# Graph attention with a binary layer: the adjacency's bf16 copies in 104 small pieces over both attention layers

## What was changed

Each attention layer now makes half of the bf16 copies. In the windows of step 0, 2, 4 and 6 of each pair GpSimd issues one copy of 32 rows: 13 pairs x 4 steps x 2 layers = 104 pieces. Each layer has its own semaphore for them and waits for its 52 pieces at its end. The sign product of the second tile of a pair, its eviction and its store come eight windows after the end of its pair instead of seven, in step 1 of a pair instead of step 0.

```diff
+CAST_ROWS = 32
+CAST_STEPS = (0, 2, 4, 6)
...
+    adj_cast = sems["adj_cast"][layer]
...
-                        for t, at in late_tiles(w, 5, 7):
+                        for t, at in late_tiles(w, 5, 8):
                             store_products(t)
...
-                    made_now = list(late_tiles(w, 5, 7)) if last_layer else []
+                    made_now = list(late_tiles(w, 5, 8)) if last_layer else []
                     for t, at in made_now:
                         sign_product(t, w)
...
-                    for t, at in late_tiles(w, 5, 7) if last_layer else ():
+                    for t, at in late_tiles(w, 5, 8) if last_layer else ():
                         keep_product(t)
...
-                    if last_layer and w % 3 == 2 and casts < T:
-                        pool.dma_start(adj_t16[casts * P:(casts + 1) * P, :],
-                                       adj_t[casts * P:(casts + 1) * P, :]).then_inc(adj_cast, 16)
-                        casts += 1
-                if last_layer:
-                    assert casts == T
-                    pool.wait_ge(adj_cast, 16 * T)
+                    if step_of(w) in CAST_STEPS:
+                        n = (first_pair + pair_of(w)) * len(CAST_STEPS) + CAST_STEPS.index(step_of(w))
+                        pool.dma_start(adj_t16[n * CAST_ROWS:(n + 1) * CAST_ROWS, :],
+                                       adj_t[n * CAST_ROWS:(n + 1) * CAST_ROWS, :]).then_inc(adj_cast, 16)
+                pool.wait_ge(adj_cast, 16 * J * len(CAST_STEPS))
```

More of the change, by code:

```diff
@@ L134, in build @@
             "adj_checked", "pad_zeroed", "weight_loaded", "negative_made", "signs_made", "signs_turned",
-            "above", "bits_turned", "sign_products", "products_kept", "products_stored", "adj_cast")}
+            "above", "bits_turned", "sign_products", "products_kept", "products_stored")}
         sems.update({name: [sem(f"{name}{r}") for r in range(count)] for name, count in (
             ("x_loaded", 4), ("x_turned", 4), ("keys_turned", 2), ("adj_loaded", 3), ("row_loaded", 2), ("first_loaded", 2), ("stored", 2),
-            ("project_chain", LAYERS), ("attend_chain", LAYERS))})
+            ("project_chain", LAYERS), ("attend_chain", LAYERS), ("adj_cast", LAYERS))})
         sems["q_ready"] = [[sem(f"q_ready{b}{n}") for n in range(3)] for b in (0, 1)]
@@ L529, in attend @@
             sems[n] for n in ("weight_loaded", "negative_made", "signs_made", "signs_turned"))
-        above, bits_turned, sign_products, products_kept, products_stored, adj_cast = (
-            sems[n] for n in ("above", "bits_turned", "sign_products", "products_kept", "products_stored", "adj_cast"))
+        above, bits_turned, sign_products, products_kept, products_stored = (
+            sems[n] for n in ("above", "bits_turned", "sign_products", "products_kept", "products_stored"))
+    adj_cast = sems["adj_cast"][layer]
     J = T // 2
@@ L907, in _ @@
             def _(pool):
-                casts = 0
                 for w in range(windows):
```

## What the kernel has to compute

```python
def _gat_layer(x, W, adj):
    proj = x @ W                                  # W: 512 x 1024
    Wh, Ws = jnp.split(proj, 2, axis=-1)
    scores = Wh @ Ws.T
    a = jax.nn.softmax(scores, axis=-1) * adj
    out = a @ Wh
    out = out + x
    return jax.nn.leaky_relu(out, 0.01)
...
x = _layernorm(x + two_gat_layers(x, adj, W_stack))
bw = jnp.sign(weight)
ba = jnp.maximum(jnp.sign(x), 0.0)
out = relu(adj @ (ba @ bw.T))
x = _layernorm(x + out)
```

## Baseline

| quantity | value |
|---|---|
| time, median of 3 runs | 2454.01 us (2451.74 to 2456.82) |
| profiled execution: own time, span | 2466.29 us, 2464.5 us |
| TensorE matmul busy | 2175.1 us (88%) |
| VectorE, ScalarE, GpSimd busy | 62%, 37%, 27% |
| GpSimd's copies: 832 KB each, from issue to landing | 7.8 us (x26) |
| queue of the copies, share of 16 DMA engines over the span | 5.1% |

### One profiled run, no edit

The page is one execution under the profiler, slowest core; times in us unless marked ns, Lnnn a source line. Parts: engine busy times, 40 slices in busy tenths (PEclk is TensorE's granted clock), DMA queues, the critical chain, the costliest instruction groups (busy, mean ns, idle before and its releaser), DMA issues. The chain is left out here.

```text
span 2464.5 us, 38703 instructions
## 1 busy us (share of the span) xinstructions
PE 2175.1 (88%) x13260; PEld 1304.2 (53%) x13260; DVE 1527.5 (62%) x3933; ACT 914.9 (37%) x2071; POOL 677.1 (27%) x599
## 2 busy tenths in 40 slices
PE   3987999999999999949968899889888998899599
PEld 1434666666666666614335555555555555565244
DVE  3664777777777777755644656556565565567255
ACT  5663434344333434325642334333333333333000
POOL 1872222222222222206742222222222222222000
PEclk9998999999999999969989999999999999999799
DMA  5886655566666666537877778677767777665675
GB/s 171 173 178 147 131 133 126 132 133 146 134 141 141 138 137 140 121 121 180 186 172 149 154 148 167 137 162 162 155 136 159 165 145 163 133 152 127 224 245 185
DMA packets 733231, 378.97 MB, mean 154 GB/s; under 512 B 640816, under 2 KB 654128, under 8 KB 732208
## 3 DMA queue, kind: packets, MB, share of 16 engines
q1 hardware_dynamic: 724304, 340.77, 61.3%
q0 software_dynamic: 1248, 22.15, 5.1%
q10 hardware_dynamic: 7488, 13.63, 1.7%
HBM read 204.60 MB, written 59.64 MB: 107 GB/s over the span
## 5 line engine op out<-in xcount | busy, mean ns | idle before, releaser
L785 PE MATMUL p_out_a<-values,probs_t_a 128*128 128x512 f16 x4056 | 981.3, 385 | 88.1 <-DMA probs_t_a<-halves_a 87.9
L761 PE MATMUL p_scores_a<-keys_t,q_t_a 128*128 128x256 f16 x6552 | 826.8, 277 | 65.1 <-DMA q_t_a<-values 33.5
L917 POOL TENSOR_TENSOR row_a<-row_a,adj_rows_a 128x512 f32<-128x512 f32 (+1 forms) x364 | 447.6, 1247 | 1417.2 <-ACT row_a L871 1358.4
L761 PEld LDWEIGHTS p_scores_a<-keys_t,q_t_a 128*128 128x128 f16 x6552 | 646.5, 99 | 273.4 <-DMA q_t_a<-values 34.5
L785 PEld LDWEIGHTS p_out_a<-values,probs_t_a 128*128 128x128 f16 x4056 | 398.5, 99 | 481.2 <-issue 119.4
L863 ACT ACTIVATE row_a<-p_scores_a 128x256 f32<-128x256 f32 x468 | 179.1, 383 | 933.9 <-PE p_scores_a L761 933.4
L977 DVE SCALAR_TENSOR_TENSOR halves_a<-row_a,halves_a 128x512 f16<-128x512 f32 (+1 forms) x364 | 260.4, 715 | 284.4 <-ACT halves_a L884 283.3
L500 PE MATMUL p_rows_p<-w_p,x_t_p 128*128 128x512 f16 x1248 | 280.7, 386 | 89.0 <-DMA x_t_p<-x_p 88.7
L996 DVE SCALAR_TENSOR_TENSOR acc_a<-acc_a,factor_a,p_out_a 128x512 f32<-128x512 f32 x312 | 232.8, 746 | 195.4 <-PE p_out_a L785 190.0
L871 ACT ACTIVATE row_a<-row_a,shift_a,scales 128x512 f32<-128x512 f32 (+1 forms) x364 | 280.6, 773 | 132.0 <-DVE shift_a L967 132.0
L932 DVE CUSTOM_DVE_ANT_0 row_a<-row_a,p_scores_a 128x256 f32<-128x256 f32 x468 | 196.0, 419 | 121.9 <-PE p_scores_a L761 117.0
(11 more groups left out here) (102 smaller groups left out, 1286.1 us busy)
## 6 DMA issues: line engine op xcount, KB each, us to landing
adj_rows_a<-adj_rows SPq DMA_DIRECT2D x312, 256.0 KB, 3.2
adj_t<-adj_blocks POOLq DMA_DIRECT2D x26, 832.0 KB, 7.8
adj_b<-adj_t SPq DMA_DIRECT2D x26, 832.0 KB, 4.5
s_rows<-sum_rows_p SPq DMA_DIRECT2D x26, 512.0 KB, 2.9
x_rows_a<-x_rows SPq DMA_DIRECT2D x39, 256.0 KB, 3.5
values<-x_rows SPq DMA_DIRECT2D x13, 512.0 KB, 5.4
adj_rows_a<-adj_rows SPq DMA_DIRECT2D x52, 128.0 KB, 3.0
x_mid<-work_a SPq DMA_DIRECT2D x26, 256.0 KB, 3.4
```

Of the source, the lines that this page charges most:

```text
L761: last = pe.matmul(bank(w, name), queries(pair_of(w), q_block, qh, c), keys_t[:, kh, k_block, c, cols], start=(first and c == 0 and n == 0 ...
L785: last = pe.matmul(p_out[:, u], probs_t[:, slot(w), u, ph * tiles + j, :], values[:, 4 * step_of(w) + j, vh, :], start=(j == 0 and n == 0) ...
L917: pool.tensor_tensor(piece, piece, adj_rows[:, n % ADJ_RING, 0:width(w)], ALU.mult).then_inc(masked, 1)
```

## A guess before measuring

TensorE was taken to bound both attention layers. Copies' 110 us plus 5 us for the sign product less 25 us for pieces gave 90 us, from 2454 us to about 2364 us, 8 times in 10 between 2330 and 2415 us.

## On the chip

Run time went down by 3.2%.

| | before | after |
|---|---|---|
| time, median of 4 runs | 2454.9 us (2451.74 to 2456.82) | 2376.64 us (2373.69 to 2381.21) |
| span of the profiled execution | 2464.5 us | 2377.0 us |
| first attention layer, first to last score product | 852.4 us | 872.0 us |
| second attention layer, first to last score product | 993.3 us | 883.4 us |

The ratio of after to before is 0.9684, with a 95% interval of 0.9663 to 0.9705: 3.2% faster, 78 us. The second layer gave up 110 us and the first took on 20 us. (The two lower lines are from the starts of the score products in the traces.)

What follows compares the result with a forecast made beforehand.

Steps and rivals of the forecast that it cites:

- Copies cost about 110 us, 70 us of waits and 40 us of clock: Second attention layer: copies cost TensorE about 70 us of waits and, at a clock 0.05 lower over some 800 us, about 40 us.
- The delay goes with the bytes, so a quarter fits into the slack: Both layers: a quarter-size piece delays a transpose by about 1.25 us against slack of 1.0 us or more; 0 to 0.3 us shows.
- Pieces give back 25 us: Both attention layers: 104 pieces at up to 0.3 us give back up to 31 us, taken as 25 us.
- The later sign product gains 5 us: Sign product meets a finished accumulation after a full window; of 8.9 us of waits in all, 5 us taken as gain.
- A delay with a fixed part per transfer could make it slower: At 2.5 us delay, 104 pieces each stall TensorE 1.5 us, 156 us, some 2500 us; slower by over 0.2%: chance 0.08.

## Afterwards

### Why the prediction was right, and where a term was too small

The main cause of the 78 us: the copies that turn the adjacency into bf16 were issued right ahead of the DMA transposes of probabilities that TensorE waits for, and delayed them. A whole copy of 128 rows delayed a transpose by up to 5.0 us and cost 4.4 us of the kernel's time (26 copies, 114 us); a piece of 32 rows right ahead of a transpose delays it by some 1.3 us, of which slack (the time a transpose may be late before TensorE waits) hides most, and costs 0.35 us (100 pieces, 35 us). That the place is the cause, and not the copying as such, is shown by moving whole copies alone: with one whole copy in each pair of row tiles, in both layers, an issue earlier in the same window took the kernel from 2435.2 to 2340.7 us. With nearly all pieces left out the kernel took 2341.6 us, so of a possible 113 us the change got 78 us.

The time, 2376.6 us, lies within the range and 13 us above the 2364 us that were forecast. The terms of the sum, one by one:

- *Copies cost about 110 us, 70 us of waits and 40 us of clock.* Right as a sum. The copies cost 114 us against a kernel without them, or 106 us when each is compared with the kernel before in its own group of runs. The waits for probabilities fell from 69.7 to 14.3 us in the middle of the second layer, and the granted clock rose from 0.94 to 1.00 between 1600 and 1800 us. Over the whole layer the waits were 81.0 us, and 3.3 us with the copies left out, so they are nearer 78 us than 70 us (the 25 waits of 69.7 us, taken as one for each of the 26 copies, lie in a stretch with 23 copies; the whole layer has 30 waits); that the rest is the clock's follows by subtraction and was not measured by itself. The clock was part of the price because the stalls were long: after an idle 4.02 us six matmuls took 2.72 us, which is TensorE's lower level of 1.2 GHz, and after an idle 0.49 us they took 1.46 us, the higher level of 2.4 GHz.
- *The delay goes with the bytes, so a quarter fits into the slack.* Right in the main. In one place (the first layer, step 4, the fifth of a pair's seven windows) transposes were late by 4.8, 2.9 and 1.6 us behind 128, 64 and 32 rows. With pieces of 64 rows the kernel took 2419.8 us, 1.5 us for each of 52 pieces, which is 2.5 us less 1.0 us of slack, as worked out before the run. The size decided, not the layer: with all small pieces in the second layer it took 2384.9 us, with whole copies spread over both layers 2435.2 us.
- *Pieces give back 25 us.* Too small: 35 us, and this is most of the 13 us between the forecast and the time; the few us left are within the difference between groups of runs. The price of a piece was taken as alike for all steps and at most 0.3 us. Moving the piece of step 2 (the third of the seven windows) to step 3 took the kernel to 2353.5 us, so a piece at step 2 costs 0.9 us more than one at step 3, 23 us for the 26; all pieces at steps 0, 3, 4 and 6 together cost 12 us, 0.1 us each. That the forecast came so near is in part luck: it took 0.24 us for every piece, where a quarter of them cost about 1 us each and the others 0.1 us on average. At step 2 the transposes of the next pair's queries run ahead of those of the probabilities. In the first layer these then start 2.3 us behind the piece's issue instead of 0.6 us as at steps 0 and 4 (medians of 13), so that the piece's delay adds to a lateness that is there already; in one pair the transpose took 3.62 us and TensorE waited 2.08 us. That this lateness is why step 2 is dear is read from the rows and was not tested alone.
- *The later sign product gains 5 us.* Consistent. With the product of a tile's signs and the weight's signs made a window later in the kernel before, and nothing else changed, the kernel gave a ratio of 0.9981 (0.9965 to 0.9998), 0.5 to 8.6 us, and the waits put down to it went from 8.9 to 0.9 us.
- *A delay with a fixed part per transfer could make it slower.* It did not: half as many pieces of twice the size cost 78 us instead of 35 us.

What the prediction did not see is that size was only one way out. With the whole copies of 128 rows issued before the exponentials at step 4, 6.7 us ahead of the next transpose in the second layer and 3.9 us in the first, the kernel took 2340.7 us; issued behind the masks at the same step, 2435.2 us. With the 32-row pieces placed that early and away from step 2 it took 2337.4 us. Small pieces in the old place make the collision short; another place takes it away or leaves so little of it that slack hides the rest.

The Trainium skill's page "DMA: Bandwidth & Descriptors", section "Queues, rings and completion order", says that the queues share the same 16 DMA engines and that each engine goes round its queues packet by packet. The traces agree that the copies' queue and the transposes' queue are not independent: the whole copies kept the engines busy for 5.1% of 2464.5 us, 4.8 us for each of 26, close to the 5.0 us by which a transpose was late at most. How the packets alternate within such a delay was not tested here. The same page, section "Bandwidth", advises to batch transfers to 1 MiB or more, by figures for loads into SBUF. Small pieces do use the engines less well (6.6% of 2377.0 us for 104, 1.5 us each, 6.0 us for four against 4.8 us for one whole copy), but the kernel's time went the other way, since what TensorE waited for was the one copy ahead of a transpose and not the engines' time in sum.

### What to carry to other kernels

When a bulk DMA shares the engines with a short one that the bounding engine waits for, ask first when each is issued: put the bulk one behind the last urgent transfer of a step, where the next is about its landing time off (6.7 us for a copy that landed in 7.0 us was enough here), and check it against every urgent transfer of the cycle, not just the one that showed the wait. If it can't be moved, cut it until one piece's delay fits into the slack; the price fell faster than the size here (4.4, 1.5 and 0.35 us for 128, 64 and 32 rows, though not all at the same steps). When an early issue seems not to help, read where the new waits stand: here the pieces of one step of seven hid the whole gain; moving them away from it took the early pieces from 2379.0 to 2337.4 us.

### What the runs showed of the hardware

- GpSimd's DMA that changes fp32 to bf16 in DRAM landed in 7.8, 5.3 and 3.8 us for 832, 416 and 208 KB: a quarter of the size takes half the time.
- The row of a transpose issued 0.6 us behind such a copy lasts longer on SyncE's queue (6.26 us instead of 1.24 us), so what stands behind it in that queue is late too. In the first layer VectorE's waits for the adjacency's rows, which are loaded from that queue, rose from 6.8 to 22.9 us with the pieces and were 2.9 us with early pieces away from step 2.
